# Graph layer and attention kernel: V as two fp16 parts with a scale made on the chip, four products for P.V, and another batch norm chain

## The edit

- V has two fp16 parts instead of three bf16 parts. ScalarE writes the first from PSUM with a scale, VectorE the second in one pass, and GpSimd's two passes (split_v) are gone. P.V has four products for six.
- The scale is made on the chip at the end of phase one: ScalarE squares and sums the V weights, TensorE sums over the partitions, VectorE and GpSimd finish it. Its inverse is applied where the softmax scales are copied from PSUM.
- The batch norm sums of all graphs but the last are taken while the last graph is still on TensorE, and the factors are first spread to two graphs alone; the rest is spread at the start of phase two.
- The affine pass of the first graph in phase two is shared between GpSimd and ScalarE.
- The low parts of the expert weights are shared between VectorE and GpSimd. The first graph's product with the expert takes both products with the high weights first, and waits for the low ones behind them.
- The order tables of phase two stay as they are.

The declarations of semaphores and buffers that go with this are left out.

```diff
@@ -42,7 +42,9 @@
 BN_EPS = 1e-5
 BIG = 3.0e38
 HALF = KT // 2
-VW = 3 * HD
+VW = 2 * HD
+
+V_TOP = 2.0 ** 15
 HH = H // 2
 QUAD = HPT
 PT_SLOTS = 2 * QUAD
...
@@ -151,6 +159,20 @@
 
             eng.wait_ge(which, value)
             eng.sem_inc(waits_passed, 1)
+
+
+        kept = out_moments[:].rearrange("p b k s -> p (b k s)")
+        kept_onehot = kept[:, 480:480 + E * B].rearrange("p (e b) -> p e b", e=E)
+        eab = kept[:, 480 + E * B:480 + E * B + 2 * E * KT].rearrange("p (s e k) -> p s e k", s=2, e=E)
+
+        def apply_bn_to(dve, bs, then):
+
+            count = bs.stop - bs.start
+            pv = kept[:, 0:E * KT * count].rearrange("p (b k e) -> p b k e", b=count, k=KT)
+            for s in range(2):
+                then(dve.tensor_tensor(pv, kept_onehot[:, :, bs].rearrange("p e b -> p b e").unsqueeze(2).to_broadcast([P, count, KT, E]),
+                                       eab[:, s].rearrange("p e k -> p k e").unsqueeze(1).to_broadcast([P, count, KT, E]), ALU.mult))
+                then(dve.tensor_reduce(bn_apply[:, s, bs], pv, AX_X, ALU.add))
 
         with ExitStack() as one:
             expert_hi = sb("expert_hi", [P, E * KT, D], F32R, one)
...
@@ -299,8 +322,17 @@
                     pool.tensor_tensor(attn_lo[:, i], attn_raw[:], attn_hi[:, i].bitcast(F32),
                                        ALU.subtract).then_inc(attn_lo_ready, 1)
 
+                def expert_low(e):
+                    k = KT * (e + 1) - 1
+                    pool.wait_ge(expert_hi_ready, k + 1)
+                    pool.tensor_tensor(expert_lo[:, k], raw_w[:, k], expert_hi[:, k].bitcast(F32),
+                                       ALU.subtract).then_inc(expert_lo_pool, 1)
+
                 normaliser(0, 0)
+                expert_low(0)
                 normaliser(0, 1)
+                for e in range(1, E):
+                    expert_low(e)
                 split_adj(0, 0)
                 split_adj(0, 1)
 
...
@@ -323,6 +355,8 @@
 
                 pool.wait_ge(bn_var_ready, 1)
                 pool.tensor_tensor(einv, evar, bn_half[:], ALU.pow).then_inc(bn_inv_step, 1)
+                pool.wait_ge(wv_square_taken, 1)
+                pool.tensor_tensor(v_scale[:, 0:1], wv_square[:, 2:3], neg_half[:, 0:1], ALU.pow).then_inc(v_scale_ready, 1)
 
             @block.scalar
             def _(act):
...
@@ -374,6 +408,15 @@
                     pair(i, False)
                 pair(PAIRS - 1, True)
 
+
+                act.wait_ge(attn_hi_ready, 3 * KT)
+                act.wait_ge(ht_in_psum, B)
+                for n in range(2):
+                    if n == 1:
+                        act.wait_ge(wv_square_ready, 1)
+                    act.activation(h[:, 1], attn_hi[:, 2 * KT + HALF * n:2 * KT + HALF * (n + 1)].bitcast(F32), ACT.Square,
+                                   accum_out=wv_square[:, n:n + 1]).then_inc(wv_square_ready, 1)
+
             @block.vector
             def _(dve):
                 def row_moments(i, u):
...
@@ -438,10 +481,10 @@
                 choice = (logits_out, take_best, take_first)
 
                 def expert_low(e):
-                    for k in range(KT * e, KT * (e + 1)):
+                    for k in range(KT * e, KT * (e + 1) - 1):
                         dve.wait_ge(expert_hi_ready, k + 1)
                         dve.tensor_tensor(expert_lo[:, k], raw_w[:, k], expert_hi[:, k].bitcast(F32),
-                                          ALU.subtract).then_inc(expert_lo_ready, 1)
+                                          ALU.subtract).then_inc(expert_lo_dve, 1)
 
                 row_moments(0, 0)
                 expert_low(0)
...
@@ -471,47 +514,61 @@
                                 choice[n](ni, nu)
                         if not more:
                             count_graphs()
+                            graph_sums(slice(0, B - 1), B - 1)
+                            return
                         dve.wait_ge(out_t_ready, b + 1)
                         for k in range(KT):
                             op = dve.bn_stats(out_moments[:, b, k], out_t[:, u, k])
                         op.then_inc(out_moments_ready, 1)
 
+                def graph_sums(bs, ready):
+
+                    dve.wait_ge(out_moments_ready, ready)
+                    m = out_moments[:, bs].rearrange("p b k s -> p s k b")
+                    half = float(N // 2)
+                    dve.tensor_tensor(gtmp[:, 0, :, bs], m[:, 1], m[:, 1], ALU.mult)
+                    dve.tensor_tensor(gtmp[:, 1, :, bs], m[:, 4], m[:, 4], ALU.mult)
+                    then(dve.tensor_tensor(gsum[:, 0, :, bs], m[:, 1], m[:, 4], ALU.add))
+                    then(dve.tensor_tensor(gtmp[:, 0, :, bs], gtmp[:, 0, :, bs], gtmp[:, 1, :, bs], ALU.add))
+                    then(dve.tensor_tensor(gsum[:, 1, :, bs], m[:, 2], m[:, 5], ALU.add))
+                    dve.tensor_scalar(gsum[:, 0, :, bs], gsum[:, 0, :, bs], half, None, ALU.mult)
+                    then(dve.scalar_tensor_tensor(out=gsum[:, 1, :, bs], in0=gtmp[:, 0, :, bs], scalar=half, in1=gsum[:, 1, :, bs],
+                                                  op0=ALU.mult, op1=ALU.add))
+
+                def expert_sums():
+                    mask = onehot.unsqueeze(2).to_broadcast([P, E, KT, B])
+                    for s in range(2):
+                        then(dve.tensor_tensor(pick, gsum[:, s].unsqueeze(1).to_broadcast([P, E, KT, B]), mask, ALU.mult))
+                        then(dve.tensor_reduce(esum[:, s], pick, AX_X, ALU.add))
+
+                def last_graph():
+                    dve.wait_ge(out_t_ready, B)
+                    for k in range(KT):
+                        op = dve.bn_stats(out_moments[:, B - 1, k], out_t[:, 1, k])
+                    op.then_inc(out_moments_ready, 1)
+                    graph_sums(slice(B - 1, B), B)
+                    expert_sums()
+                    for s in range(2):
+                        then(dve.tensor_tensor(emean[:, s], esum[:, s], ecount.unsqueeze(2).to_broadcast([P, E, KT]), ALU.mult))
+                    then(dve.tensor_tensor(etmp, emean[:, 0], emean[:, 0], ALU.mult))
+                    then(dve.tensor_tensor(evar, emean[:, 1], etmp, ALU.subtract))
+                    dve.tensor_scalar(evar, evar, BN_EPS, None, ALU.add).then_inc(bn_var_ready, 1)
+                    then(dve.tensor_copy(kept_onehot, onehot))
+                    dve.wait_ge(wv_square_in_psum, 1)
+                    dve.tensor_scalar(wv_square[:, 2:3], ps_ht[:, 0, 0:1], -2.02 * D / V_TOP ** 2, 1e-36, ALU.mult, ALU.max).then_inc(wv_square_taken, 1)
+                    dve.wait_ge(bn_inv_step, 1)
+                    then(dve.tensor_tensor(eab[:, 0], einv, bn_gb[:, 0], ALU.mult))
+                    then(dve.tensor_tensor(etmp, emean[:, 0], eab[:, 0], ALU.mult))
+                    then(dve.tensor_tensor(eab[:, 1], bn_gb[:, 1], etmp, ALU.subtract))
+                    apply_bn_to(dve, slice(0, 2), then)
+                    dve.wait_ge(v_scale_ready, 1)
+                    dve.reciprocal(v_scale[:, 1:2], v_scale[:, 0:1])
+
                 pair(0, False)
                 with hinted(dve, 1, PAIRS - 1) as i:
                     pair(i, False)
                 pair(PAIRS - 1, True)
-
-
-                dve.wait_ge(out_moments_ready, B)
-                m = out_moments[:].rearrange("p b k s -> p s k b")
-                half = float(N // 2)
-                dve.tensor_tensor(gtmp[:, 0], m[:, 1], m[:, 1], ALU.mult)
-                dve.tensor_tensor(gtmp[:, 1], m[:, 4], m[:, 4], ALU.mult)
-                then(dve.tensor_tensor(gsum[:, 0], m[:, 1], m[:, 4], ALU.add))
-                then(dve.tensor_tensor(gtmp[:, 0], gtmp[:, 0], gtmp[:, 1], ALU.add))
-                then(dve.tensor_tensor(gsum[:, 1], m[:, 2], m[:, 5], ALU.add))
-                dve.tensor_scalar(gsum[:, 0], gsum[:, 0], half, None, ALU.mult)
-                then(dve.scalar_tensor_tensor(out=gsum[:, 1], in0=gtmp[:, 0], scalar=half, in1=gsum[:, 1],
-                                              op0=ALU.mult, op1=ALU.add))
-                mask = onehot.unsqueeze(2).to_broadcast([P, E, KT, B])
-                for s in range(2):
-                    then(dve.tensor_tensor(pick, gsum[:, s].unsqueeze(1).to_broadcast([P, E, KT, B]), mask, ALU.mult))
-                    then(dve.tensor_reduce(esum[:, s], pick, AX_X, ALU.add))
-                for s in range(2):
-                    then(dve.tensor_tensor(emean[:, s], esum[:, s], ecount.unsqueeze(2).to_broadcast([P, E, KT]), ALU.mult))
-                then(dve.tensor_tensor(etmp, emean[:, 0], emean[:, 0], ALU.mult))
-                then(dve.tensor_tensor(evar, emean[:, 1], etmp, ALU.subtract))
-                dve.tensor_scalar(evar, evar, BN_EPS, None, ALU.add).then_inc(bn_var_ready, 1)
-                dve.wait_ge(bn_inv_step, 1)
-                then(dve.tensor_tensor(eab[:, 0], einv, bn_gb[:, 0], ALU.mult))
-                then(dve.tensor_tensor(etmp, emean[:, 0], eab[:, 0], ALU.mult))
```

(99 more changed lines are left out.)

## The program it belongs to

```python
def reference(x, adj, ...):
    def _L0_gnn_ref(x, adj, router_w, router_b, expert_w, bn_gamma, bn_beta):
        B, N, H, E = (64, 256, 512, 4)
        BN_EPS = 1e-05
        scores = x.mean(axis=1) @ router_w + router_b
        top1 = jnp.argmax(scores, axis=-1)
        n_exp = expert_w.shape[0]
        W = expert_w[top1]
        support = jnp.einsum('bnh,bhk->bnk', x, W)
        out = jnp.einsum('bnm,bmk->bnk', adj, support)
        s = jax.ops.segment_sum(out.sum(axis=1), top1, num_segments=n_exp)
        ss = jax.ops.segment_sum((out * out).sum(axis=1), top1, num_segments=n_exp)
        cnt = jax.ops.segment_sum(jnp.ones_like(top1, dtype=out.dtype), top1, num_segments=n_exp) * out.shape[1]
        cnt = jnp.maximum(cnt, 1.0)[:, None]
        mean = s / cnt
        var = ss / cnt - mean * mean
        m = mean[top1][:, None, :]
        inv = jax.lax.rsqrt(var[top1][:, None, :] + BN_EPS)
        y = (out - m) * inv * bn_gamma[top1][:, None, :] + bn_beta[top1][:, None, :]
        return jax.nn.relu(y)

    def _L1_gnn_ref(x, spatial_encoding, edge_encoding, Wq, Wk, Wv, Wo):
        NUM_HEADS = 16
        B, N, D = x.shape
        H = NUM_HEADS
        hd = D // H
        scale = D ** (-0.5)

        def split_heads(t):
            return t.reshape(B, N, H, hd).transpose(0, 2, 1, 3)
        q = split_heads(x @ Wq.T)
        k = split_heads(x @ Wk.T)
        v = split_heads(x @ Wv.T)
        bias = (spatial_encoding + edge_encoding)[:, None]
        a = jnp.einsum('bhnd,bhmd->bhnm', q, k) * scale + bias
        row_nonzero = jnp.any(a != 0, axis=-1, keepdims=True)
        a = jnp.where(row_nonzero, a, -jnp.inf)
        p = jax.nn.softmax(a, axis=-1)
        p = jnp.where(jnp.isnan(p), 0.0, p)
        o = jnp.einsum('bhnm,bhmd->bhnd', p, v)
        o = o.transpose(0, 2, 1, 3).reshape(B, N, D)
        return o @ Wo.T
    h = jnp.maximum(_layernorm(x, axis=-1), 0.0)
    x = x + _L0_gnn_ref(h, adj, L0_gnn_router_w, L0_gnn_router_b, L0_gnn_expert_w, L0_gnn_bn_gamma, L0_gnn_bn_beta)
    h = jnp.maximum(_layernorm(x, axis=-1), 0.0)
    x = x + _L1_gnn_ref(h, adj, adj, L1_gnn_Wq, L1_gnn_Wk, L1_gnn_Wv, L1_gnn_Wo)
    return x
```

## Where the time went without the edit

| | value |
|---|---|
| time, median of 3 runs | 1591.73 us (1590.79 to 1592.18) |
| the profiled execution, its own time | 1589.76 us |
| its span | 1588.0 us |
| TensorE matmul busy | 1475.4 us, 93% |
| TensorE weight load busy | 1271.4 us, 80% |
| VectorE busy | 1266.9 us, 80% |
| ScalarE busy | 1229.2 us, 77% |
| GpSimd busy | 1118.7 us, 70% |
| mean granted TensorE clock | 0.984 |

### Its profile

One profiled execution on the slowest core, in us unless ns is written; L12 is line 12 of the kernel. 1 busy time (PEld: TensorE's weight loads), 2 busy tenths in 40 slices (PEclk: granted clock), 3 DMA queues, 4 the chain that ended last, 5 costly groups with the idle time before them and its releaser, 6 DMA issues. The chain is left out here.

```text
span 1588.0 us, 53967 instructions
## 1 busy us (share of the span) xinstructions
PE 1475.4 (93%) x16642; PEld 1271.4 (80%) x16642; DVE 1266.9 (80%) x4209; ACT 1229.2 (77%) x3633; POOL 1118.7 (70%) x1387
## 2 busy tenths in 40 slices
PE   3999999993899999999999999999999999999985
PEld 2888888883788888888888888888888888888874
DVE  5555555554888898989989998989898899989884
ACT  4555555541888889988899998989888899989884
POOL 3333443432788888888888888888888888888864
PEclk9999999996999999999999999999999999999998
DMA  5443334422689877777777877777877777777876
GB/s 186 146 144 135 131 133 144 145 93 80 121 158 169 155 165 165 167 165 178 168 154 164 169 167 160 159 167 165 166 170 176 159 159 168 167 167 155 167 115 122
DMA packets 599204, 243.99 MB, mean 154 GB/s; under 512 B 545906, under 2 KB 562290, under 8 KB 599154
## 3 DMA queue, kind: packets, MB, share of 16 engines
q1 hardware_dynamic: 599154, 243.38, 67.9%
HBM read 75.52 MB, written 33.55 MB: 69 GB/s over the span
## 5 line engine op out<-in xcount | busy, mean ns | idle before, releaser
L849 POOL TENSOR_TENSOR prob<-prob 128x512 f16<-128x512 f32 x512 | 594.8, 1170 | 106.3 <-ACT prob L937 95.8
L929 ACT ACTIVATE prob<-a,least 128x256 f32<-128x256 f32 x1024 | 507.9, 499 | 2.6 <-POOL prob L849 1.6
L1018 DVE CUSTOM_DVE_ANT_0 a<-ps_s,bias 128x256 f32<-128x256 f32 x1024 | 375.0, 419 | 55.1 <-PE ps_s L1150 44.5
L1120 PE MATMUL ps_g<-h2t,attn_hi 128*128 128x256 f32 x2048 | 337.2, 287 | 3.0 <-DVE out_t L1006 2.3
L1026 DVE TENSOR_REDUCE nonzero<-a 128x2 f32<-128x512 f32 x512 | 336.9, 679 | 0.0
L937 ACT ACTIVATE prob<-prob 128x512 f16<-128x512 f32 x512 | 314.9, 622 | 7.5 <-DMA pt<-prob 4.6
L1120 PEld LDWEIGHTS ps_g<-h2t,attn_hi 128*128 128x128 f32 x2048 | 284.1, 190 | 13.5 <-DVE result L1050 7.3
L1169 PE MATMUL ps_o<-pt,v 128*32 128x256 f16 x6144 | 181.8, 274 | 31.3 <-POOL v L840 28.6
L1120 PE MATMUL ps_g<-h2t,attn_lo 128*128 128x256 f32 x1024 | 206.9, 284 | 0.0
L1169 PEld LDWEIGHTS ps_o<-pt,v 128*32 128x32 bf16 x6144 | 160.6, 97 | 45.8 <-issue 33.7
L929 ACT ACTIVATION_READ_ACCUMULATOR prob<-a,least 128x1 f32 x1024 | 194.4, 190 | 0.0
(11 more groups left out here) (109 smaller groups left out, 2594.2 us busy)
## 6 DMA issues: line engine op xcount, KB each, us to landing
x_in<-in_x SPq DMA_DIRECT2D x32, 512.0 KB, 4.3
out_t_scratch<-out_t SPq DMA_DIRECT2D x32, 512.0 KB, 3.0
h<-in_x SPq DMA_DIRECT2D x32, 512.0 KB, 4.8
out_t<-out_t_scratch SPq DMA_DIRECT2D x32, 512.0 KB, 3.9
out<-result SPq DMA_DIRECT2D x64, 256.0 KB, 2.3
adj_t_in<-in_adj_t SPq DMA_DIRECT2D x32, 256.0 KB, 3.3
adj_in<-in_adj SPq DMA_DIRECT2D x32, 256.0 KB, 4.9
pt<-prob SPq DMA_TRANSPOSE x512, 3.3
```

The costliest lines, as they stand in the source:

```text
L849: pool.tensor_tensor(prob16[:, h % 4, 1], prob[:, h % PROBS], prob16[:, h % 4, 0], ALU.subtract).then_inc(p_lo_ready, 1)
L929: op = act.activation(prob[:, h % PROBS, t], a[:, h % AS, t], ACT.Exp, bias=least[:, h % AS, t:t + 1], scale=-1.0, accum_out=row_sum[:, u, ...
L1018: op = dve.tensor_tensor_reduce(a[:, h % AS, t], ps_s[:, h % QUAD, t], bias[:, u, t], -1.0, BIG, ALU.add, ALU.min, least[:, h % AS, t:t + 1])
L1120: op = pe.matmul(ps_g[:, QK_BANK[t], w * N:(w + 1) * N], (attn_hi, attn_lo)[s][:, w * KT + k, t * P:(t + 1) * P], h2t[:, m, k], start=((s, ...
```

## On the chip

Run time went down by 1.3%.

The changed kernel took 1569.51 us (median of 4 runs, 1567.80 to 1575.56), against 1591.77 us before. The ratio is 0.9868, with a 95% interval of 0.9845 to 0.989: 1.3% faster. The prediction had 1531 us, so about a third of the forecast 61 us came. The profiled execution of the changed kernel, 1575.56 us with a span of 1573.8 us, is the slowest of the four, and its mean granted clock (0.971) is the lowest of them (0.971 to 0.975; before 0.984).

A forecast was written before the change was run, and what follows sets the result against it. The prediction took TensorE to bound the attention phase, with VectorE and ScalarE close behind. From 1591.7 us it took 55 (attention), 4 (boundary) and 2 (start), about 1531 us, with 1503 to 1556 us in 8 of 10 cases.

The forecast's parts named there:

- TensorE bounds the attention phase: Attention phase, steady stretch of 1130 us: TensorE busy 1092.1 us sets the time; four products for six save 60.6 us.
- The wait for GpSimd's third part of V: Before P.V, TensorE idles 28.6 us for GpSimd's late third part; VectorE's existing pass writing the second part mostly removes it.
- About 55 us of 89: Attention phase: at most 89 us from fewer products and the wait; VectorE's and ScalarE's chains let about 55 us through.
- About 2 us at the start and 4 us at the boundary: Start: high expert weights first, about 2 us; phase boundary: smaller spreading, halved affine pass and earlier sums, about 4 us.
- The strongest way to the other side: Attention phase: VectorE's and ScalarE's fixed orders already pace graphs, TensorE's gain becomes waits, extra scaling costs: 1596 us; slower 0.02.

## Review

### Why the prediction was wrong

The main cause: in the attention phase no engine's sum of work sets the pace of the changed kernel, but loops of dependences through TensorE, VectorE, ScalarE, GpSimd and the transposing DMA do. The product of probabilities and V runs in four blocks per graph, one for each four heads (P.V blocks). The change took 1.87 us of this work per graph from TensorE; a graph at full clock became only 1.0 us shorter (36.5 to 35.5 us). TensorE's idle time at these blocks grew from 0.8 us, ahead of the first one and for GpSimd's part of V, to 1.8 us, ahead of the second one and for the transposed probabilities. Behind that wait TensorE's clock fell to half for 3.4 us in nine of some thirty graphs of the profiled execution; in the steady part that made 37.1 us of 35.5. Filling the wait with 0.95 us of repeated products made the kernel 15.2 us faster (1569.5 to 1554.3 us).

The account of the 22 us:

| | us |
|---|---|
| 31 graphs at 35.5 for 36.5 us | -31 |
| start and boundary (first copy of V at 391.6 for 395.9 us) | -4.3 |
| cost of the low clock (1569.5 against 1554.3 us with the wait in part filled) | +15 |
| sum | -20 |
| measured | -22.3 |

Step by step:

- "TensorE bounds the attention phase": this step failed. TensorE was busy 97% of the time before the change, but loops through the other engines were only about 1 us per graph shorter: with a third of the products alone taken away from the kernel before, which is 58 us of TensorE, the time fell by 13.5 us (1592.7 to 1579.2 us). And in the changed kernel it is the place that counts: the same 0.95 us of repeated products per graph gave 1554.3 us at the first P.V block and 1586.4 us at the second, against 1569.5 us without.
- The wait for GpSimd's third part of V should mostly go, up to 28.6 us: that wait went, but another stood right behind it. With as much work in P.V as before the change and GpSimd's passes gone, a graph took 36.3 us, 0.2 us less than before: about 6 us over 31 graphs is what these passes, called off the path, had cost. The transposed probabilities arrive almost when GpSimd's part of V did.
- About 55 us of 89 would be had, because VectorE would be 97% full and ScalarE close behind: mis-sized, and for the wrong reason; the 55 us came from no sum. The pace gave 31 us. With VectorE's busy share taken from 92% down to 82%, by searching only half of each row for nonzero scores, a graph became 0.25 us shorter, and then a chain through SyncE's issues of the transposes held it; without the operands of the scale, which are 0.35 us of ScalarE per graph, the time did not move (1569.3 us). VectorE and ScalarE take part by the places of their operations in the loops, not by their sums.
- The clock wasn't in the prediction at all. It is what separates a gain of about 35 us, more than half of the 61 us forecast, from the 22 us measured.
- About 2 us at the start and 4 us at the boundary between the phases: the start gave 1.9 us. The boundary gave 2.4 us: the spreading shrank from 3.4 to 0.8 us as forecast, but GpSimd's half of the affine pass took 1.86 us for 1.1 us, and the copy ahead of it 1.05 us for 0.19 us, while VectorE spread the factors of the other graphs: 1.6 us in all, about what the boundary fell short by. That the two hinder each other was only read from the trace, not tested.
- "The strongest way to the other side", TensorE's gain turning into waits: this is the mechanism that acted, in part, but the extra scaling had no share in it. I gave it too little of the expected case.

Open: what makes the clock fall in one graph and not in the next. With the second P.V block computed twice TensorE waited 1.8 us in each graph as well, and the clock fell in two graphs, not nine. The 15 us (17 us by the ratios to the kernel before) are the difference of two kernels that differ by the repeated first block alone, and the clock is what the traces show to differ with it: the same 28 graphs took 1011.3 us with nine falls (from 453.3 to 1464.6 us) and 998.7 us with one (from 452.9 to 1451.7 us), which is 1.6 us for each fall. The profiled execution of the changed kernel is the slowest of four, so others may have fewer falls than nine. About 2 us of the 22 stay unexplained.

### What to carry to other kernels

In a software pipeline where the engines are busy 83 to 97%, don't take an engine's busy share for the bound: follow one period round, and count of the work that you remove only what lies between the wait that you know and its own releaser. Here several such loops lay within 1 us of each other, and cutting one only uncovered the next. A new TensorE wait can cost more than it idles: here 1.8 us once per graph brought the lower clock in some graphs, at 1.6 us each time, and repeated products ahead of the wait, 0.95 us per graph, made the kernel 15 us faster.

### What the runs showed of the hardware

- Behind TensorE's idle times of 1.7 to 2.0 us, once per 35.5 us, the granted clock fell to half (1.2 GHz) for 3.4 us in six steady graphs of the changed kernel and left the others alone; three more falls stood behind longer waits. With steady idle times of 0.6 us (as much P.V work as before, without GpSimd's passes), 0.8 us (the kernel before), 1.0 us (the first P.V block twice) and 1.7 us (the short search) it never fell in the steady graphs, and with 1.8 us and the second P.V block twice it fell in one of them. In the run with 0.6 us it did not fall behind early waits of 1.8 to 2.7 us either. A fall cost 1.6 us.
- ScalarE's copy of 128x512 from PSUM took 593 ns, and 683 ns with a scale read from SBUF per partition; without the operand it was back at 593 ns. The Trainium skill, "ScalarE: Activation LUTs", section "What ACT_TABLE_LOAD costs", gives about 93 ns for each operand that is read per partition; the trace agrees, with 90 ns. VectorE's subtraction over 128x512 from PSUM took 683 ns as a plain subtraction and 744 ns with the product by such a scalar in it.
- GpSimd's affine pass over 128x256 took 0.56 us each in the steady part and 0.93 us (1.86 for two) at the boundary, where VectorE's product of two SBUF tensors and its reduction ran beside it. A GpSimd copy of 128x8, 0.19 us elsewhere, took 1.05 us there and ended 0.06 us after such a product.
